# An eight-core two-layer transformer block: inputs of its first attention grouped, weight sums and folds moved

## The chip, the cores and the metric

One Trainium2 chip, all 8 cores, one program without communication between cores: each core computes 128 of the 1,024 rows of the output. The metric is the device time of one execution, in microseconds (us), of the slowest core.

## What is computed

Two gated layers over x (4 sequences of 256 tokens, 256 channels) with a context of 4 x 256 tokens, 64 channels. The change concerns the first layer: grouped-query attention of normalised x on the normalised context (16 query heads, 4 key/value heads of 16 channels, rotary positions, causal), and a ternary FFN whose weights are rounded to -1, 0, 1 by their mean absolute value.

```python
x = x + tanh(g_xattn[0]) * attention0(layernorm(x), ctx) @ w_out.T
x = x + tanh(g_ffn[0])   * bitffn(layernorm(x))       # weights ternary, activations 8 bit
x = x + tanh(g_xattn[1]) * latent_attention(layernorm(x), ctx)
x = x + tanh(g_ffn[1])   * mixture_of_64_experts(layernorm(x))

def _weight_quant(w):
    scale = 1.0 / jnp.clip(jnp.mean(jnp.abs(w)), EPS, None)
    return jnp.clip(jnp.round(w * scale), -1.0, 1.0) / scale
def _bitlinear(x, w, b):
    return jnp.einsum('bsd,hd->bsh', _act_quant(x), _weight_quant(w)) + b
```

The first four lines sum up the reference's body; the functions are cut from it.

## The kernel before, in words

Rows lie on 128 partitions. Every engine has a stream written out by hand, and named semaphores join them; nothing is scheduled by a compiler, so the order of a stream is the order of its code. An engine that waits holds all that stands behind it.

**Inputs.** SyncE (SP) and ScalarE issue DMAs on a queue each. SP's: x, two pieces of the constants (rotary tables for layer 0; identity and causal mask), w1, w2, w_out, eight transfers of fold weights (512 KB each), the rest of the constants and parameters, then query weights and experts. ScalarE's: ctx, and the early parameters (gates, q and k norm weights). Transfers run nearly without a break until 80 us.

**Start.** TensorE (PE) runs WARM["start"] filler matmuls (keep_clock, L832). VectorE computes the sums of squares of ctx, then the statistics of x; ScalarE takes roots; GpSimd scales, weights and rotates the keys into k_strips (L470 to L480), VectorE the queries into q_strips. PE turns both (L840, L844).

**First attention.** 16 heads in four sets of four (SETS). For a set s: scores (L861) in banks 0 to 3; maxima on VectorE (L1212, mask and negated maximum in one pass); exps on ScalarE (L625); turn_probs on PE (L872) into banks 4 and 5; evacuate_pT, the first half on VectorE (L1219), the second on ScalarE (L632); values(s) on PE (L892): the sums of the weights by a matmul with ones, then the weighted values. Two sets form a pair c; normalise_sets(c) on VectorE takes the reciprocal of the sums (L1226) and the product oT (L1228). After both, PE applies w_out (L928), and VectorE adds to x (L1258).

**Weight sums.** absolutes(n) on ScalarE (L640) and w2_absolutes(n) on VectorE (L1238) sum |w1| and |w2| by halves; weight_sum(n) on PE (L907) adds over partitions; weight_scale(n) on VectorE makes w_scale (L1243, L1244). GpSimd rounds w1 by it (L494), in halves, and ScalarE takes the signs into bf16 (L655). Behind the signs ScalarE loads the table for Sqrt (L570), then takes the root for the second norm (L562), which VectorE's step (L1268) waits for.

**Folds.** Products of weights for the latent attention, two for each of 8 head pairs (fold_keys L787, fold_output L796), 16 in all. FOLDED says how many are done at which point of PE's stream, FOLD_BANK in which PSUM bank, and FOLD_BY_DVE which are copied out by VectorE instead of ScalarE. Points and fillers (WARM) lie where PE would wait.

## Time and profile before

| | us |
|---|---|
| median of 3 runs (136.76 to 137.05) | 136.97 |
| the profiled execution, its own time | 136.68 |
| its span, first to last instruction, slowest core (3) | 134.9 |
| spans of the other cores | 134.2 to 134.7 |
| PE busy | 122.8 (91%) |
| VectorE busy | 87.3 (65%) |
| ScalarE busy | 79.0 (59%) |
| GpSimd busy | 42.3 (31%) |

The span is what the profile's positions count in; the execution's time has 1.8 us around it. Busy shares cover stages with different limits: fillers count as PE's work. The first layer takes the first 44 us; what a change there is worth is read from the waits of that stage, one engine's row against the next.

### The profile page before, as it was taken

How to read it: one execution, taken by the hardware profiler on the slowest of the kernel's cores; microseconds unless marked ns; L12 is line 12 of the kernel's file. 1: busy time of each engine (PE TensorE's matmuls, PEld its weight loads, DVE VectorE, ACT ScalarE, POOL GpSimd, SP SyncE). 2: the span in 40 equal slices, each digit the busy share in tenths (PEclk: the TensorE clock that was granted, in tenths of full speed). 3: DMA queues.
4: the chain of work that ended last, by engine and by line, in shares of the span. 5: the costliest groups of instructions: out<-in, count | busy, mean ns of one | idle time of the engine just before them, and what ended most of it. 6: DMA issues, size and time to landing. Idle time of an engine off the chain costs nothing.

```text
span 134.9 us, 2637 instructions; the slowest of 8 cores (134.2 to 134.9 us)
## 1 busy us (share of the span) xinstructions
PE 122.8 (91%) x904; PEld 86.1 (64%) x904; DVE 87.3 (65%) x209; ACT 79.0 (59%) x190; POOL 42.3 (31%) x78
## 2 busy tenths in 40 slices
PE   6997689997969679999999999789999999999992
PEld 2353467764455557767766666458688888888880
DVE  0844975699985346778877944037657877878521
ACT  4516898497569353665554462138568867777230
POOL 4380000603910014797897997020000000000000
PEclk9999999999999999999999999999999999999999
DMA  6899999999999999999999960000000000000001
GB/s 115 167 331 307 322 313 355 309 307 317 339 322 328 327 343 322 333 330 324 342 335 332 320 253 29 5 0 2 0 2 0 0 0 5 0 0 0 0 0 39
DMA packets 6476, 25.21 MB, mean 187 GB/s; under 512 B 1088, under 2 KB 1600, under 8 KB 6208
## 3 DMA queue, kind: packets, MB, share of 16 engines
q1 hardware_dynamic: 6048, 24.83, 57.0%
q10 hardware_dynamic: 416, 0.23, 0.9%
q8 instruction: 7, 0.11, 0.3%
q14 instruction: 5, 0.04, 0.1%
HBM read 24.92 MB, written 0.13 MB: 186 GB/s over the span
## 4 chain that ended last, share of the span: by engine, by line
PE 77%; DVE 11%; ACT 4%; POOL 3%; issue 3%; DVEq 0%; POOLq 0%
PE pair_bank L1115 17%; PE pair_bank L1140 10%; PE pair_bank L832 8%; PE pair_bank L994 4%; PE pair_bank L1069 3%; PE pair_bank L1005 3%; PE pair_bank L1060 3%; PE pair_bank L892 3%; PE pair_bank L1041 3%; PE pair_bank L1129 3%; PE pair_bank L1051 3%; PE pair_bank L787 2%; PE pair_bank L1008 2%; PE pair_bank L872 2%; PE pair_bank L1027 2%
## 5 line engine op out<-in xcount | busy, mean ns | idle before, releaser
L832 PE MATMUL pair_bank<-filler 128*128 128x512 bf16 x47 | 14.1, 451 | 1.3 <-POOL filler L454 1.3
L1389 DVE TENSOR_TENSOR act_u<-silu,pair_bank 128x256 f32<-128x256 f32 x16 | 6.7, 421 | 9.1 <-ACT silu L755 8.3
L536 POOL TENSOR_TENSOR own_cos<-own_cos,partner_sin 128x384 f32<-128x384 f32 x7 | 7.0, 997 | 17.5 <-DVE partner_sin L1326 17.5
L755 ACT ACTIVATE silu<-pair_bank,rstd 128x256 f32<-128x256 f32 (+1 forms) x17 | 7.8, 464 | 7.8 <-PE pair_bank L1115 7.7
L689 ACT ACTIVATE probs_all<-pair_bank,lneg 128x256 f32<-128x256 f32 x16 | 7.4, 470 | 7.3 <-DVE lneg L1334 7.3
L832 PEld LDWEIGHTS pair_bank<-filler 128*128 128x128 bf16 x47 | 5.1, 113 | 8.8 <-issue 4.7
L994 PE MATMUL pair_bank<-hT,query_raw 128*128 128x128 f32 x64 | 8.7, 279 | 1.2 <-DVE hT L1309 0.6
L994 PEld LDWEIGHTS pair_bank<-hT,query_raw 128*128 128x128 f32 x64 | 7.8, 192 | 1.7 <-issue 1.7
L368 POOL TENSOR_TENSOR own_low<-own_quads,w_high 128x256 fp32r<-128x256 f32 x12 | 8.8, 753 | 0.0
L570 ACT ACT_TABLE_LOAD x6 | 7.7, 1283 | 1.8 <-issue 1.7
L1323 DVE TENSOR_TENSOR own_cos<-pair_bank,c_sb 128x384 f32<-128x384 f32 x8 | 4.5, 558 | 6.4 <-PE pair_bank L1008 6.4
L765 ACT COPY actT<-pair_bank 128x256 f32<-128x256 f32 x16 | 6.0, 373 | 3.5 <-PE pair_bank L1129 2.4
L625 ACT ACTIVATE probs_all<-masked,negmax 128x256 f32<-128x256 f32 x16 | 6.8, 498 | 1.8 <-DVE negmax L1212 1.8
L1346 DVE COPY probsT_all<-pair_bank 128x512 f32<-128x512 f32 x8 | 5.5, 692 | 3.4 <-PE pair_bank L1051 3.4
L1212 DVE CUSTOM_DVE_ANT_0 masked<-pair_bank,c_sb 128x256 f32<-128x256 f32 x16 | 5.8, 421 | 2.7 <-PE pair_bank L861 2.7
L543 POOL TENSOR_SCALAR probs_all<-probs_all,linv 128x256 f32<-128x256 f32 x16 | 7.4, 476 | 0.5 <-DVE linv L1340 0.5
L1392 DVE TENSOR_TENSOR act_w<-act_u,comb 128x256 f32<-128x256 f32 x16 | 6.8, 425 | 0.5
L494 POOL TENSOR_SCALAR w_raw<-w_raw,w_scale 128x1024 f32<-128x1024 f32 x2 | 2.2, 1119 | 14.8 <-DVE w_scale L1244 14.8
L697 ACT COPY q_heads<-pair_bank 128x256 f32<-128x256 f32 x8 | 3.0, 372 | 6.3 <-PE pair_bank L994 6.3
L1069 PE MATMUL pair_bank<-mout,ctxT 128*128 128x256 f32 x16 | 5.5, 428 | 0.9 <-ACT ctxT L709 0.9
L1005 PE MATMUL pair_bank<-q_heads,query_raw 128*128 128x128 f32 x32 | 5.6, 296 | 0.9 <-DVE partner_sin L1326 0.9
L1334 DVE TENSOR_REDUCE lneg<-pair_bank 128x2 f32<-128x512 f32 x8 | 5.5, 690 | 1.0 <-PE pair_bank L1041 1.0
(237 smaller groups left out, 319.0 us busy)
## 6 DMA issues: line engine op xcount, KB each, us to landing
fold_raw<-experts SPq DMA_DIRECT2D x6, 768.0 KB, 26.5
fold_raw<-fold_w SPq DMA_DIRECT2D x8, 512.0 KB, 16.2
query_raw<-query_w SPq DMA_DIRECT2D x8, 448.0 KB, 19.1
own_quads<-experts SPq DMA_DIRECT2D x4, 768.0 KB, 20.6
query_raw<-experts SPq DMA_DIRECT2D x4, 768.0 KB, 18.8
w_raw<-w SPq DMA_DIRECT2D x2, 1024.0 KB, 10.1
w_raw<-experts SPq DMA_DIRECT2D x2, 768.0 KB, 20.6
par<-params SPq DMA_DIRECT2D x1, 640.0 KB, 21.3
```

The source lines that it names most:

```text
L368: return eng.tensor_tensor(quad_lo(q)[:, lo:hi], quad(q)[:, lo:hi], quad_hi(q).bitcast(F32)[:, lo:hi], ALU.subtract)
L536: nc.gpsimd.tensor_tensor(own_cos[p % 2][:], own_cos[p % 2][:], partner_sin[p % 2][:], ALU.add).then_inc(roped, 1)
L543: last = nc.gpsimd.tensor_scalar(probs[p % 4][:, j], probs[p % 4][:, j], linv[:, h:h + 1], 0.0, ALU.mult, ALU.add)
L570: nc.scalar.activation(table_warm[:, n:n + 1], ones[:, 0:1], func)
L689: last = nc.scalar.activation(probs[p % 4][:, j], bank[j][:, 0:T], ACT.Exp, bias=lneg[:, h:h + 1], accum_out=lsum[:, h:h + 1])
L755: nc.scalar.activation(silu[n % 2][:, 0:w], bank[n % 4][:, 0:w], ACT.Silu, scale=rstd[:]).then_inc(silu_done, 1)
L832: nc.tensor.matmul(free_bank, filler[:, 0:P], filler[:], start=True, stop=True)
L994: last = nc.tensor.matmul(bank[7][:, j * P:(j + 1) * P], wq[:, dk, j], hT[:, dk], start=(dk == 0), stop=(dk == KD - 1))
L1005: nc.tensor.matmul(bank[2][:, j * P:(j + 1) * P], w[:, j * P:(j + 1) * P], q[:, j], start=True, stop=True)
L1069: nc.tensor.matmul(bank[3][:, 0:D], ctxT[p % 2][:], mout[:, p], start=(p == 0), stop=(p == HP - 1)).then_inc(lout_done, 1)
L1115: last = nc.tensor.matmul(bank[n % 4][:, 0:w], h[:, k], src[:, k * w:(k + 1) * w], start=(i == 0), stop=(i == len(products) - 1))
L1140: last = nc.tensor.matmul(acc, actT[n % 2][:, c], quad(n - 1)[:, at:at + D], start=False, stop=(n == QUADS and c == 1))
```

## The change

In the first attention alone:

- *Transfers.* ctx and the k norm weights come in one (kin, 96 KB, ScalarE's queue); gates, q norm weights and layer 0's rotary tables in another (qin, 178 KB, second on SP's queue). The identity is issued by ScalarE, the causal mask by SP. Fold weights of pair 0 are issued ahead of w1, parameters of the FFN after pair 3.
- *Roots last.* GpSimd and VectorE multiply by weights and tables first and by the root of the variance last. VectorE takes statistics of x before those of ctx.
- *Sets.* ScalarE's weight sums of w1 stand behind its last exps (one before, one after its last copy), the folds of the sets are gone: folds 0 and 1 stand behind the first scores, fold 2 between the two halves of w_out's product, four at "norm" and five at "h1". For sets 2 and 3 PE does both sums before both values. weight_scale(0) on VectorE stands behind the second normalisation, w2's first sum before the first.
- *Fillers:* start 18 for 24, scores 1 for 4, attn 1 for 3, gelu 2 for 4. Folds by VectorE: 0, 5, 6, 9, 10, 11, 15.

```diff
-FOLDED = {"set 1": 1, "set 2": 2, "set 3": 4, "set 4": 5, "norm": 9, "h1": 12, "turned": 13, "y": 16}
+FOLDED = {"scores": 2, "attn": 3, "norm": 7, "h1": 12, "turned": 13, "y": 16}
 POINTS = list(FOLDED)
-FOLD_BANK = (7, 7, 7, 3, 4, 7, 5, 3, 4, 7, 6, 3, 1, 0, 6, 3)
-FOLD_BY_DVE = (7, 8, 9, 10, 13, 15)
-WARM = {"start": 24, "scores": 4, "attn": 3, "norm": 1, "gelu": 4, "y": 1, "router": 10}
+FOLD_BANK = (7, 6, 7, 3, 4, 5, 7, 6, 3, 7, 0, 1, 6, 3, 0, 6)
+FOLD_BY_DVE = (0, 5, 6, 9, 10, 11, 15)
+WARM = {"start": 18, "scores": 1, "attn": 1, "norm": 1, "gelu": 2, "y": 1, "router": 10}
...
             sp.dma_start(x_sb[:], x).then_inc(x_in, 16)
-            sp.dma_start(c_sb[:, 0:CONSTS_ROPE], consts[:, 0:CONSTS_ROPE]).then_inc(rope_in, 16)
-            sp.dma_start(c_sb[:, CONSTS_ROPE:CONSTS_EARLY], consts[:, CONSTS_ROPE:CONSTS_EARLY]).then_inc(c_in, 16)
+            sp.dma_start(qin[:], queries_in).then_inc(qin_in, 16)
+            sp.dma_start(c_sb[:, P:CONSTS_EARLY], consts[:, P:CONSTS_EARLY]).then_inc(causal_in, 16)
+            def fold_weights(p):
+                sp.dma_start(fold_raw[:, p * FW:(p + 1) * FW], fold_w[p]).then_inc(fold_in[p], 16)
+            fold_weights(0)
             sp.dma_start(w_raw[:, 0], w1).then_inc(w1_in, 16)
...
-            act.dma_start(ctx_sb[:], ctx.rearrange("(i p) d -> p i d", p=P)).then_inc(ctx_in, 16)
-            act.dma_start(par[:, 0:PARAMS_EARLY], params[:, 0:PARAMS_EARLY]).then_inc(par_in, 16)
+            act.dma_start(kin[:], keys_in).then_inc(kin_in, 16)
+            act.dma_start(c_sb[:, 0:P], consts[:, 0:P]).then_inc(ident_in, 16)
...
-            g.wait_ge(ctx_in, 16)
-            g.wait_ge(k_root, 1)
-            own(nc.gpsimd.tensor_tensor(kn[:], ctx_sb[:], rk[:, 1:].unsqueeze(2).broadcast_to([P, KT, DC]), ALU.mult))
-            g.wait_ge(par_in, 16)
-            own(nc.gpsimd.tensor_tensor(kn[:], kn[:], kw, ALU.mult))
-            g.wait_ge(rope_in, 16)
+            g.wait_ge(kin_in, 16)
+            own(nc.gpsimd.tensor_tensor(kn[:], ctx_sb, kw, ALU.mult))
+            g.wait_ge(qin_in, 16)
...
-            nc.gpsimd.tensor_tensor(k_strips[:, :, :, 0:HD], grouped(kr), grouped(ktmp), ALU.add).then_inc(kr_ready, 1)
+            g.wait_ge(k_root, 1)
+            for i in range(KT):
+                nc.gpsimd.tensor_scalar(k_strips[:, i, :, 0:HD], grouped(kr)[:, i], rk[:, 1 + i:2 + i], 0.0, ALU.mult, ALU.add
+                                        ).then_inc(kr_ready, 1)
...
-                if s in (1, 2):
-                    absolutes(s - 1)
+                if s == 0:
+                    copy_folds("scores")
+                if s == SETS:
+                    absolutes(0)
                 if s >= 1:
                     evacuate_pT(s - 1)
-                if s >= 2:
-                    copy_folds(f"set {s - 1}")
+            absolutes(1)
+            copy_folds("attn")
...
             scores(0)
-            keep_clock(WARM["scores"], bank[7])
+            folds("scores")
+            keep_clock(WARM["scores"], bank[5])
             scores(1)
...
-                if s == SETS - 1:
-                    pe.wait_ge(negmax_ready, QH)
-                    weight_sum(0)
                 if s + 2 < SETS:
                     scores(s + 2)
-                if s >= 1:
+                if 1 <= s < SETS - 1:
                     values(s - 1)
-                    folds(f"set {s}")
-            keep_clock(WARM["attn"], bank[1])
+            for part in range(2):
+                for s in (SETS - 2, SETS - 1):
+                    sums_or_values(s, part)
+            weight_sum(0)
             pe.wait_ge(wout_in, 16)
             for k in range(KD):
                 pe.wait_ge(oT_sb, k + 1)
                 last = nc.tensor.matmul(bank[1][:, 0:D], oT[:, k], wout_sb[:, k], start=(k == 0), stop=(k == KD - 1))
+                if k == 0:
+                    folds("attn")
+                    keep_clock(WARM["attn"], bank[5])
...
                 if s == SETS - 1:
                     normalise_sets(0)
-                    weight_scale(0)
                 evacuate_pT(s)
-            w2_absolutes(0)
+                if s == SETS - 2:
+                    w2_absolutes(0)
             normalise_sets(1)
+            weight_scale(0)
             w2_absolutes(1)
```

PE at the end of attention, before: from the turn of the last set (L872) on. Its rows are sums (one_strips) and values (v_strips) of a set, folds (fold_raw), weight sums (w_abs) and w_out's product.

```order
L872 MATMUL pair_bank<-c_sb,probs_all 128x128 x8
L907 MATMUL pair_bank<-w_abs,ones 128x1 x2
L892 MATMUL pair_bank<-probsT_all,one_strips 32x128 x8
L892 MATMUL pair_bank<-probsT_all,v_strips 32x128 x8
L787 MATMUL pair_bank<-fold_raw 128x128 x2
L796 MATMUL pair_bank<-fold_raw 64x256 x2
L892 MATMUL pair_bank<-probsT_all,one_strips 32x128 x8
L892 MATMUL pair_bank<-probsT_all,v_strips 32x128 x8
L787 MATMUL pair_bank<-fold_raw 128x128 x2
L832 MATMUL pair_bank<-filler 128x512 x3
L928 MATMUL pair_bank<-wout_sb,oT 128x256 x2
```

The same stretch of PE in the changed kernel:

```order
L889 MATMUL pair_bank<-c_sb,probs_all 128x128 x8
L905 MATMUL pair_bank<-probsT_all,one_strips 32x128 x16
L905 MATMUL pair_bank<-probsT_all,v_strips 32x128 x16
L928 MATMUL pair_bank<-w_abs,ones 128x1 x2
L947 MATMUL pair_bank<-wout_sb,oT 128x256
L801 MATMUL pair_bank<-fold_raw 128x128 x2
L849 MATMUL pair_bank<-filler 128x512
L947 MATMUL pair_bank<-wout_sb,oT 128x256
```

The weight sum of w1 has moved from before set 2's sums to behind all values, and three folds have left the stretch, while one other stands inside w_out's product.

VectorE, before, from the copy of set 2's turned probabilities (probsT_all) on; psum_inv and oT are a normalisation, w_abs a sum of w2, w_mean and w_scale the scale of w1:

```order
L1219 COPY probsT_all<-pair_bank 128x512
L1226 RECIPROCAL psum_inv<-pair_bank 128x128
L1228 TENSOR_TENSOR oT<-pair_bank,psum_inv 128x128
L1243 TENSOR_SCALAR w_mean<-pair_bank 128x1
L1244 RECIPROCAL w_scale<-w_mean 128x1
L1219 COPY probsT_all<-pair_bank 128x512
L1238 TENSOR_REDUCE w_abs<-w_raw 128x1
L1226 RECIPROCAL psum_inv<-pair_bank 128x128
L1228 TENSOR_TENSOR oT<-pair_bank,psum_inv 128x128
L1238 TENSOR_REDUCE w_abs<-w_raw 128x1
L1258 SCALAR_TENSOR_TENSOR x_sb<-pair_bank,tg,x_sb 128x256
```

VectorE in the changed kernel, same stretch:

```order
L1241 COPY probsT_all<-pair_bank 128x512
L1260 TENSOR_REDUCE w_abs<-w_raw 128x1
L1248 RECIPROCAL psum_inv<-pair_bank 128x128
L1250 TENSOR_TENSOR oT<-pair_bank,psum_inv 128x128
L1241 COPY probsT_all<-pair_bank 128x512
L1248 RECIPROCAL psum_inv<-pair_bank 128x128
L1250 TENSOR_TENSOR oT<-pair_bank,psum_inv 128x128
L1265 TENSOR_SCALAR w_mean<-pair_bank 128x1
L1266 RECIPROCAL w_scale<-w_mean 128x1
L1260 TENSOR_REDUCE w_abs<-w_raw 128x1
L1282 SCALAR_TENSOR_TENSOR x_sb<-pair_bank,tg,x_sb 128x256
```

The scale of w1 now follows the second normalisation instead of the first, and a sum of w2 stands before the first.

ScalarE, before, from the second weight sum of w1 (L640) to the activation behind the Sqrt table (L570); ternary are the signs:

```order
L640 ACTIVATE qk_room,w_abs<-w_raw 128x1024
L632 COPY probsT_all<-pair_bank 128x512
L611 COPY qk_room<-pair_bank 128x256
L625 ACTIVATE probs_all<-masked,negmax 128x256 x4
L632 COPY probsT_all<-pair_bank 128x512
L611 COPY mout<-pair_bank 128x256
L632 COPY probsT_all<-pair_bank 128x512
L611 COPY qk_room<-pair_bank 128x256
L611 COPY mout<-pair_bank 128x256
L655 ACTIVATE ternary<-w_raw,unround 128x1024 x2
L570 ACT_TABLE_LOAD
L570 ACTIVATE table_warm<-ones 128x1
```

ScalarE in the changed kernel, from its copy of set 1 on:

```order
L645 COPY probsT_all<-pair_bank 128x512
L638 ACTIVATE probs_all<-masked,negmax 128x256 x4
L645 COPY probsT_all<-pair_bank 128x512
L653 ACTIVATE qk_room,w_abs<-w_raw 128x1024
L645 COPY probsT_all<-pair_bank 128x512
L653 ACTIVATE qk_room,w_abs<-w_raw 128x1024
L624 COPY qk_room<-pair_bank 128x256
L670 ACTIVATE ternary<-w_raw,unround 128x1024 x2
L584 ACT_TABLE_LOAD
L584 ACTIVATE table_warm<-ones 128x1
```

Both weight sums now stand behind the last exponentials, around the last copy, and one copy of a fold instead of four stands before the signs.

## Rows read from the trace of the kernel before

**Rows 1.** Cores: span and mean granted clock of TensorE.

```profile
core 3: 134.9 us, clock 1.000
...
core 7: 134.2 us, clock 0.999
```

**Rows 2.** Timeline of core 3's start: start us, us, engine, line, what, [wait <- by].

```profile
1.30 8.13 PE L832 MATMUL pair_bank<-filler 128*128 128x512 bf16 x24 [1.30 <-POOL filler L454]
...
5.86 0.70 POOL L472 TENSOR_TENSOR kn<-kn,par 128x128 f32<-128x128 f32 x1 [0.90 <-DMA par<-params]
...
6.82 2.12 PEld L832 LDWEIGHTS pair_bank<-filler 128*128 128x128 bf16 x10 [0.28 <-issue]
...
7.88 0.52 POOL L480 TENSOR_TENSOR k_strips<-kr,ktmp 128x128 f32<-128x128 f32 x1
...
9.27 0.38 PE L840 MATMUL pair_bank<-c_sb,k_strips 128*128 128x128 f32 x2
```

**Rows 3.** Timeline of PE's start on core 7.

```profile
8.58 0.41 PE L840 MATMUL pair_bank<-c_sb,k_strips 128*128 128x128 f32 x2 [0.47 <-POOL k_strips L480]
```

**Rows 4.** Timeline of core 3, attention and ternary FFN.

```profile
12.77 0.71 PE L861 MATMUL pair_bank<-keysT,qT 32*128 32x256 f32 x8 [0.61 <-DVE negmax L1212]
...
15.63 1.04 ACT L640 ACTIVATE qk_room<-w_raw 128x1024 f32<-128x1024 f32 x1
...
17.24 0.08 DVE L1212 DVE_READ_ACCUMULATOR2_ANT negmax<- 128x1 f32 x1
...
17.29 0.66 PE L872 MATMUL pair_bank<-c_sb,probs_all 128*128 128x128 f32 x4 [0.91 <-ACT probsT_all L632]
...
18.65 0.42 DVE L1212 CUSTOM_DVE_ANT_0 masked<-pair_bank,c_sb 128x256 f32<-128x256 f32 x1 [0.73 <-PE pair_bank L861]
...
19.53 0.71 PE L787 MATMUL pair_bank<-fold_raw 128*128 128x128 f32 x4
...
22.19 0.96 DVE L1226 RECIPROCAL psum_inv<-pair_bank 128x128 f32<-128x128 f32 x1 [0.79 <-PE pair_bank L892]
...
24.57 2.22 POOL L494 TENSOR_SCALAR w_raw<-w_raw,w_scale 128x1024 f32<-128x1024 f32 x2 [14.79 <-DVE w_scale L1244]
24.98 1.21 DVE L1238 TENSOR_REDUCE w_abs<-w_raw 128x1 f32<-128x1024 f32 x1
...
26.62 2.19 ACT L655 ACTIVATE ternary<-w_raw,unround 128x1024 bf16<-128x1024 f32 x2
...
28.82 1.28 ACT L570 ACT_TABLE_LOAD   x1
...
29.51 0.48 DVE L1258 SCALAR_TENSOR_TENSOR x_sb<-pair_bank,tg,x_sb 128x256 f32<-128x256 f32 x1 [0.15 <-PE pair_bank L928]
...
30.12 0.20 ACT L570 ACTIVATE table_warm<-ones 128x1 f32<-128x1 f32 x1
...
31.61 0.21 DVE L1268 TENSOR_SCALAR step<-maxc,guard 128x1 f32<-128x1 f32 x1
...
38.55 1.06 PE L955 MATMUL pair_bank<-c_sb,pre 128*128 128x128 f32 x8 [1.06 <-DVE pre L1294]
...
41.19 0.48 DVE L1302 SCALAR_TENSOR_TENSOR x_sb<-pair_bank,hdeq,x_biased 128x256 f32<-128x256 f32 x1 [0.55 <-PE pair_bank L964]
```

**Rows 5.** DMA issues of cores 3, 1 and 0, one each: size, us to landing.

```profile
par<-params ACTq DMA_DIRECT2D x1, 162.0 KB, 4.5
...
par<-params ACTq DMA_DIRECT2D x1, 162.0 KB, 4.8
...
c_sb<-consts SPq DMA_DIRECT2D x1, 192.0 KB, 6.6
```

**Rows 6.** Landings of w_raw's four transfers (w1, w2, two experts), core 3.

```profile
DMA to landing us min/median/max: 8.6/15.3/22.0
```

**Rows 7.** Timeline of ScalarE on core 3, head of the latent attention.

```profile
47.94 0.62 ACT L723 CAST hi_first<-own_quads 128x512 fp32r<-128x512 f32 x1 [0.19 <-DMA own_quads<-experts]
...
52.00 0.27 ACT L703 COPY q_pair<-pair_bank 128x128 f32<-128x128 f32 x1 [1.84 <-PE pair_bank L1027]
```

More of the change, by code:

```diff
@@ L236, in flamingo_core @@
         qk_high, mout_high = sb("qk_high", [P, 3 * GW], F32R), sb("mout_high", [P, HP * D], F32R)
-        x_sb, ctx_sb = sb("x_sb", [P, D]), sb("ctx_sb", [P, KT, DC])
+        x_sb, kin, qin = sb("x_sb", [P, D]), sb("kin", [P, KINW]), sb("qin", [P, QINW])
+        ctx_sb = kin[:, 0:KT * DC].rearrange("p (i d) -> p i d", d=DC)
         c_sb, par = sb("c_sb", [P, CONSTW]), sb("par", [P, PARW])
@@ L254, in param @@
         def param(name):
-            at, w = pars[name]
-            return par[:, at:at + w]
+            for table, room in ((pars, par), (kins, kin), (qins, qin)):
+                if name in table:
+                    at, w = table[name]
+                    return room[:, at:at + w]
         ident = const("ident")
@@ L426, in _ @@
             sp.dma_start(wout_sb[:], wout).then_inc(wout_in, 16)
-            for p in range(HP):
-                sp.dma_start(fold_raw[:, p * FW:(p + 1) * FW], fold_w[p]).then_inc(fold_in[p], 16)
+            for p in range(1, 4):
+                fold_weights(p)
+            sp.dma_start(par[:], params).then_inc(par_in, 16)
+            for p in range(4, HP):
+                fold_weights(p)
             sp.dma_start(c_sb[:, CONSTS_EARLY:], consts[:, CONSTS_EARLY:]).then_inc(c2_in, 16)
-            sp.dma_start(par[:, PARAMS_EARLY:], params[:, PARAMS_EARLY:]).then_inc(par2_in, 16)
             for p in range(HP):
@@ L661, in _ @@
             warm(ACT.Sqrt)
-            copy_folds("set 4")
             act.wait_ge(b_var, 1)
@@ L815, in folds @@
                         pe.wait_ge(negmax_ready, QH)
-                    if FOLD_BANK[n] == 6:
+                    if FOLD_BANK[n] == 6 and point == "scores":
+                        pe.wait_ge(qT_sb_act, 1)
+                    elif FOLD_BANK[n] == 6:
                         pe.wait_ge(aT_sb, 1)
@@ L873, in turn_probs, with sums_or_values @@
                 last.then_inc(pT_ready, 1)
-            def values(s):
+            def sums_or_values(s, part):
                 c, n = divmod(s, 2)
@@ L904, in weight_sum @@
                 pe.wait_ge((w_abs_act, w_abs_dve)[n], 2)
+                if n == 1:
+                    pe.wait_ge(w_scale_ready, 1)
                 for half in range(2):
                     at = 2 * n + half
-                    last = nc.tensor.matmul(bank[1 + n][:, 0:1], ones[:], w_abs[:, at:at + 1], start=(half == 0), stop=(half == 1))
+                    last = nc.tensor.matmul(bank[2][:, n:n + 1], ones[:], w_abs[:, at:at + 1], start=(half == 0), stop=(half == 1))
                 last.then_inc(w_sum_ready, 1)
@@ L1457, in laid_out @@
     consts = [shape_constants(h) for h in range(HALVES)]
+    queries, kw = rows(f["g_xattn"], f["g_ffn"], f["L0_xattn_q_norm_w"]), rows(f["L0_xattn_k_norm_w"])
+    by_row = lambda a: a.reshape(KT, P, DC).transpose(1, 0, 2).reshape(P, -1)
     return [{"x": c(f["x"][core // HALVES, core % HALVES * P:(core % HALVES + 1) * P]),
-             "ctx": c(f["ctx_512"][core // HALVES]), "consts": consts[core % HALVES], **every} for core in range(CORES)]
-ARGS = ("x", "ctx", "consts", "params", "wout", "w1", "w2", "fold_w", "query_w", "shared", "experts")
+             "keys_in": np.concatenate([f["ctx_512"][core // HALVES].reshape(KT, P, DC).transpose(1, 0, 2).reshape(P, -1), kw], 1),
+             "queries_in": np.concatenate([queries, consts[core % HALVES][1]], 1),
+             "consts": consts[core % HALVES][0], **every} for core in range(CORES)]
+ARGS = ("x", "keys_in", "queries_in", "consts", "params", "wout", "w1", "w2", "fold_w", "query_w", "shared", "experts")
 def kernel(**inputs):
```

115 lines of the change are left out of this document (60 added, 55 removed).

## The prediction

> **What bounds the kernel now.** I read the cores first: the slowest, core 3, spans 134.9 us, core 7 134.2 [rows 1]. Then the timeline of the start on both. TensorE (PE) starts the first real work, the turning of the keys (L840), at 9.27 us on core 3, with no wait in front of it: the 24 filler matmuls end there, the last ten of them in 2.12 us [rows 2]. On core 7 it starts at 8.58 and waits for GpSimd's k_strips [rows 3]. Span less that start is 134.9 - 9.27 = 125.6 on core 3 and 134.2 - 8.58 = 125.6 on core 7. So the 0.7 us between these cores is the start, and what the start wins comes out at the end one for one.
>
> Behind it the timeline of attention and the ternary FFN [rows 4] shows three things. ScalarE's weight sum (L640, 1.04 us) stands before its copy of the turned probabilities, and PE's next turn waits 0.91 us for that copy. Folds (L787, up to 0.71 us each) stand on PE between one set's values and the next set's turn. And w_scale opens a second chain beside attention: GpSimd rounds w1 (2.22 us from 24.57), ScalarE takes signs (2.19 us from 26.62), then loads a table (1.28 us from 28.82). It ends just before VectorE wants the root, so step (31.61) follows x_sb (29.51) after 2.10 us without a long wait.
>
> **The change, part by part.** Times are of core 3; "A" is the start of L840 (L857 in the changed kernel).
>
> *Start.* Six fillers fewer, of the short kind: 6 x 2.12/10 = 1.27 us, so they end at 8.00 and GpSimd's chain can decide A. From par's landing it takes 5.86 to 8.40 = 2.54 us [rows 2]. In the new order the product with the k weights comes before that (it wants kin alone); left are the cosine product, two sine products, an addition and two scalings of 64 columns each: less 0.78 for L472 with its gap, plus 0.59 for the addition (L480 and a gap), plus 0.08 for the scaling in two pieces, 2.43. VectorE's chain for q keeps its number of passes. The statistics of x and of the keys swap places, and the k root comes later; but GpSimd now has that root and waits 0.90 us more for par (L472), and in the new order it wants it last. When does qin (178 KB, second on SP's queue) land? The nearest row is par, 162 KB, second on ScalarE's queue: 4.5 us after issue on core 3, 4.8 on core 1; the far one is c_sb, 192 KB, third on SP's queue, 6.6 us on core 0 [rows 5]. I take par, alike in size and place: issue at 1.15 and 4.8 on the worst core give 5.95, and **A = 8.4 on the slowest core, -0.87**. The ends: -1.27 (landing by 5.6, fillers decide) and +1.0 (landing 1.15 + 6.6 = 7.75, A = 10.2).
>
> The Trainium skill (DMA: Bandwidth & Descriptors, Anatomy of one DMA) fits a transfer by a fixed 2.0 us plus bytes over 436 GB/s, 2.4 us for qin. By that rule qin is in at 3.6 us, the fillers decide, A = 8.0 and the kernel takes 135.2. The trace speaks against it, with 4.5 us for the smaller par.
>
> *Two folds behind the first scores.* PE spends four fillers there and still waits 0.61 us for the maxima before the second scores at 12.77 [rows 4]. It has 4 x 0.21 + 0.61 = 1.5 us; two folds at 0.71 and one filler at 0.21 are 1.6: 0.1 lost at most. The cover is fold 0's data. w1 (1 MB) lands 8.6 us after its issue [rows 6], at 10.7; half the bytes in its place, behind transfers that land by some 7 us, come near 9, and PE wants them at 10.3. Were fold 0 as late as w1, 0.4 us would be lost. VectorE's copy of fold 0 (0.4) lies in its wait for the second scores.
>
> *Weight sums out of the sets.* Without L640 in front, ScalarE's copy of set 0 comes 1.04 us sooner and PE's 0.91 us wait goes. Late next are VectorE's maxima of set 2, which end at 17.32 now [rows 4]: the scores of set 3 cannot start before them, and the maxima of set 3 follow these scores by 0.78. These now start at 18.65 and would start at 17.32 - 0.87 + 0.05 + 0.78 = 17.28: -1.37, of which the start is 0.87, so this part brings 0.50. The two folds (0.6 each on the chain) leave the path between sets: -1.2. PE's turn of the last set ends 2.5 to 2.6 us sooner, near 21.1.
>
> *But VectorE's queue has grown.* It has copied set 2 at 17.28 + 1.47 + 0.69 = 19.45. Behind that now stand the w2 sum (L1238, 1.21), the first reciprocal and product (0.96 + 0.3), and only then its copy of set 3 (0.69): 22.6. PE's sums of set 3 wait for that copy: 23.25. The second reciprocal and product end at 24.6 (as sums go ahead, the values' 1.0 us lies beside the reciprocal), and weight_scale(0), now behind them, at 25.0. ScalarE's two weight sums (1.14 each) end near 22.9, in time. **w_scale is 0.5 us later than now** (24.5), although attention is ahead.
>
> *The w1 chain.* GpSimd starts at 25.1 and has its halves at 26.2 and 27.3. ScalarE begins the signs at 26.25: now it begins 0.93 us after the first half (24.57 + 1.11 to 26.62), since copies of folds hold it; that is gone. 2.19 for the signs make 28.45; 1.30 for the table, 0.1 each for the warm activation, guard and root, and 0.2 until the last is done: 30.2. PE and VectorE wait by then: values until 24.2, weight sum 0.34, half of L928 0.5, fold 0.71, filler 0.21, the other half 0.5: x_sb starts near 26.5 instead of 29.51, and VectorE would be ready for step 2.1 later, at 28.6. **Step moves from 31.61 to 30.23, -1.38**; the other 1.6 us won by attention become a new wait of VectorE for ScalarE's root. The folds of "norm" end near 29.3, so PE waits too, some 1.7 us.
>
> The Trainium skill (ScalarE: Activation LUTs, What ACT_TABLE_LOAD costs) adds a drain of 1.38 us to the load at every switch of set. With it the root would come at 31.6 and nothing be gained. The trace does not agree: signs end at 28.81, the load runs from 28.82 to 30.10, and the next activation starts at 30.12 [rows 4].
>
> *Behind it.* Five folds and two fillers instead of three and four ("h1") are 2 x 0.6 - 2 x 0.21 = 0.8 us more on PE, inside the 1.06 us that it waits before L955; one copy more of VectorE (0.4) lies in its 0.55 us wait before L1302 [rows 4]. The first expert transfer lands at 47.94 whatever comes before, as the queue is full; ScalarE waits 0.19 us for it now and would wait 1.6. The wait behind it is 1.84 us long [rows 7], and hides this.
>
> *Sum:* -1.38 against the profiled execution's own 136.68 (span 134.9 and 1.8 around it): 135.3. That execution lies 0.29 below the median of the three runs, 136.97, so the median comes to **135.6**.
>
> **The rivals.**
> - *Fillers decide* (qin by 5.6 on every core): A = 8.0, step -1.77, 135.2. For it: the skill's rule. Against: par on core 1. I count it with the forecast, 0.62 together.
> - *qin late.* Both chains now hang on one transfer, larger than the one it replaces. Each 0.1 us beyond 5.95 costs 0.1 at the end; up to 7.3 it eats the gain (135.6 to 136.9), 0.12. **The slower case** is a landing beyond 7.3: at core 0's c_sb, A = 10.2, the sum is -1.77 + 2.2 = +0.4, 137.4. For: c_sb's row. Against: par's. 0.05.
> - *TensorE's clock falls to its lower level*, 1.2 GHz, in the new wait before the turn of a_rnd, where fillers and folds stood back to back. The first 14 fillers, before the clock rose, took 0.43 us instead of 0.21 [rows 2]. L938, L945 and two to five folds at half pace are 2.6 to 4.3 us more, 0.7 of it hidden: 137.5 to 139.2. The mean granted clock of core 3 is 1.000 [rows 1], with PE waits of up to 1.1 us. 0.05.
> - *The last sets win less*: fold 0 late, or the chain of copies on VectorE longer than its parts: 136.0 to 136.8, 0.10.
> - *More gain*, if set 3's copy does not stand behind 2.5 us of other work as I read it: w_scale near 24, 134.2 to 134.7, 0.06.
>
> **How the numbers follow.** A measurement of this kernel can tell about 0.2% (0.27 us) from no change. Faster: forecast and first rival 0.62, 0.10 of late qin, 0.08 of less in the sets, more gain 0.06, together 0.86. Same: the ends of the two middle cases, 0.04. Slower: landing beyond 7.3 and the clock, 0.10. The range 134.7 to 136.6 leaves out most of "more gain", the end of late qin and both slower cases.
>
> **What would show it.** L857 near 8.4 on the slowest core, behind k_strips, not fillers; the maxima of set 3 from 17.3; w_scale near 25.0; signs from 26.2, with no gap to the table load; x_sb near 26.5, and a wait of VectorE for the root of about 1.6 us before step; granted clock 1.0 throughout; span less the start of L857 near 125.1. The prediction is wrong if w_scale comes before 24.3 or step follows maxc at once, if L857 starts after 9.3, or if the clock's row has a slice below 9.

## The result, and the profile after

The changed kernel takes 137.82 us (median of 20 runs), the kernel before 136.88 in the same 20 rounds; the ratio is **1.005, with a 95% interval of 1.003 to 1.007**: slower by half a per cent, where 135.6 was forecast. The ratio and the counts of cores below leave out executions more than 1.5% above the fastest of their kernel, three of these 20 among them; the two medians of all 20 would give 1.007. Its profiled execution took 137.70, with a span of 135.9 on core 3.

Spans and mean granted clock of each core, changed kernel:

```profile
core 1: 135.3 us, clock 0.987
core 2: 134.3 us, clock 1.000
core 3: 135.9 us, clock 0.975
core 4: 133.4 us, clock 1.000
```

In the kernel before, cores 3 and 7 stood at 134.9 and 134.2 with the clock at 0.999 or 1.000 [rows 1]. Now core 4, at full clock, is 0.8 faster than anything there, and six of the eight have a clock of 0.987 or less. The page of core 3 shows where: no slice of its clock was below 9 before.

```profile
PEclk9999999996589999999999999999999999999999
```

Timeline of core 3, start of the changed kernel (start us, us, engine, line, what, [wait <- by]):

```profile
4.50 0.45 POOL L484 TENSOR_TENSOR kr<-kn,qin 128x128 f32<-128x128 f32 x1 [0.67 <-DMA qin<-queries_in]
...
6.50 0.96 POOL L493 TENSOR_SCALAR k_strips<-kr,rk 128x64 f32<-128x64 f32 x2
...
7.07 0.78 PE L857 MATMUL pair_bank<-c_sb,k_strips 128*128 128x128 f32 x2 [0.37 <-POOL k_strips L493]
...
8.67 0.71 PE L878 MATMUL pair_bank<-keysT,qT 32*128 32x256 f32 x8 [0.39 <-DVE qT L1222]
```

PE's first scores (L878) come at 8.67; over the eight cores their mean is 9.05, against 10.10 before. The start wins 1.06 us, 0.2 more than forecast.

The same core's last sets and ternary FFN:

```profile
16.35 0.42 DVE L1234 CUSTOM_DVE_ANT_0 masked<-pair_bank,c_sb 128x256 f32<-128x256 f32 x1 [0.23 <-PE pair_bank L878]
...
21.58 0.64 PE L905 MATMUL pair_bank<-probsT_all,one_strips 128*32 128x128 f32 x16 [0.65 <-DVE probsT_all L1241]
...
22.04 0.71 PE L905 MATMUL pair_bank<-probsT_all,v_strips 128*32 128x128 f32 x17
...
23.54 0.64 PE L905 MATMUL pair_bank<-probsT_all,v_strips 128*32 128x128 f32 x15 [0.79 <-issue]
...
24.94 0.16 DVE L1266 RECIPROCAL w_scale<-w_mean 128x1 f32<-128x1 f32 x1
...
26.38 0.48 DVE L1282 SCALAR_TENSOR_TENSOR x_sb<-pair_bank,tg,x_sb 128x256 f32<-128x256 f32 x1 [0.16 <-PE pair_bank L947]
26.42 2.19 ACT L670 ACTIVATE ternary<-w_raw,unround 128x1024 bf16<-128x1024 f32 x2 [0.31 <-POOL w_raw L508]
...
28.63 1.28 ACT L584 ACT_TABLE_LOAD   x1
...
29.92 0.20 ACT L584 ACTIVATE table_warm<-ones 128x1 f32<-128x1 f32 x1
...
30.42 0.21 DVE L1292 TENSOR_SCALAR step<-maxc,guard 128x1 f32<-128x1 f32 x1 [1.82 <-ACT rstd L576]
...
31.33 0.69 PE L960 MATMUL pair_bank<-c_sb,a_rnd 128*128 128x128 f32 x2 [1.77 <-DVE a_rnd L1295]
...
32.61 1.89 PE L967 MATMUL pair_bank<-ternary,aT 128*128 128x512 bf16 x4 [0.59 <-DVE aT L1301]
...
39.57 1.04 PE L977 MATMUL pair_bank<-c_sb,pre 128*128 128x128 f32 x8
```

The step comes at 30.42 against 31.61 [rows 4], and yet the turn of the gelus (L977) comes at 39.57 against 38.55. Two things happen on the way. Within the 32 matmuls of the last values PE stands still for 0.79 us with no releaser ("issue"): the profile names nothing that it waits for. Start to end the 32 take 2.14 us (22.04 to 24.18). On core 6 of the same run they take 1.06, without a gap, so the stall costs core 3 1.08 us:

```profile
22.53 1.06 PE L905 MATMUL pair_bank<-probsT_all,v_strips 128*32 128x128 f32 x32
```

The other thing: behind PE's wait of 1.77 us the four matmuls of L967 take 1.89 us. The windows of core 3, beside those of core 4 (window, length, PE busy, number, granted clock, DMA share, GB/s), show why:

```profile
core 3: us, PE busy (x), PEclk, DMA share, GB/s
30.00:32.00 2.00, 0.67 (x2) 0.84 1.02 334
32.00:34.00 2.00, 1.41 (x5) 0.50 0.98 301
34.00:36.00 2.00, 2.00 (x8) 0.50 1.00 362
36.00:38.00 2.00, 2.00 (x9) 0.50 1.00 323
```

```profile
core 4: us, PE busy (x), PEclk, DMA share, GB/s
30.00:32.00 2.00, 0.44 (x2) 1.00 0.94 294
32.00:34.00 2.00, 1.83 (x10) 1.00 0.94 319
34.00:36.00 2.00, 2.00 (x16) 1.00 1.02 332
```

A granted 0.50 is 1.2 GHz, the lower level. Core 4 waited as long, and kept 2.4 GHz:

```profile
31.02 0.44 PE L960 MATMUL pair_bank<-c_sb,a_rnd 128*128 128x128 f32 x2 [1.77 <-DVE a_rnd L1295]
32.17 1.04 PE L967 MATMUL pair_bank<-ternary,aT 128*128 128x512 bf16 x4 [0.71 <-DVE aT L1301]
...
37.04 1.06 PE L977 MATMUL pair_bank<-c_sb,pre 128*128 128x128 f32 x8 [0.26 <-DVE pre L1318]
```

From L960 to L977 core 4 takes 6.02 us, core 3 (0.975) 8.24, core 1 (0.987) 7.17: a fall of the clock costs 1.1 or 2.2 us, depending on how long it lasts. All eight cores waited 1.76 or 1.77 us, and six fell; nothing in these rows tells the two others from them. The metric is the slowest of eight.

### The profile page after: what moved, and what is told of

Its sections match the earlier page's. It is cut to its first block, busy times and chain, and to the rows that moved or that the text cites. A ratio compares the mean times of both kernels' runs of the same rounds, so it can differ in the third digit from the quotient of the medians.

```text
span 135.9 us, 2611 instructions; the slowest of 8 cores (133.4 to 135.9 us)
## 1 busy us (share of the span) xinstructions
PE 122.4 (90%) x891; PEld 85.7 (63%) x891; DVE 87.2 (64%) x209; ACT 78.8 (58%) x189; POOL 42.7 (31%) x79
## 4 chain that ended last, share of the span: by engine, by line
PE 65%; issue 14%; POOL 6%; DVE 5%; ACT 4%; DMA 2%; SPq 0%; POOLq 0%; DVEq 0%; ACTq 0%
PE pair_bank L1137 17%; PE pair_bank L1162 10%; PE pair_bank L1016 4%; PE pair_bank L1091 3%; PE pair_bank L1027 3%; PE pair_bank L1082 3%; PE pair_bank L810 3%; PE pair_bank L1063 3%; PE pair_bank L1151 3%; PE pair_bank L1073 3%; DMA qin<-queries_in 2%; PE pair_bank L801 2%; PE pair_bank L849 2%; PE pair_bank L1030 2%; PE pair_bank L1049 2%
## 5 line engine op out<-in xcount | busy, mean ns | idle before, releaser
L849 PE MATMUL pair_bank<-filler 128*128 128x512 bf16 x34 | 9.9, 427 | 1.3 <-POOL filler L467 1.3
L849 PEld LDWEIGHTS pair_bank<-filler 128*128 128x128 bf16 x34 | 3.5, 108 | 6.4 <-issue 3.0
L801 PEld LDWEIGHTS pair_bank<-fold_raw 128*128 128x128 f32 x32 | 4.9, 216 | 3.0 <-issue 3.0
```

What stands on the lines that cost most here:

```text
L801: last = nc.tensor.matmul(dst[:, f * P:(f + 1) * P], lat(p, "wqr")[:, f * P:(f + 1) * P], lat(p, "wkr"), start=True, stop=True)
L849: nc.tensor.matmul(free_bank, filler[:, 0:P], filler[:], start=True, stop=True)
```

## The experiments

The theory: the start and the sets gain nearly what was worked out, and PE's new wait before the turn of a_rnd lets the clock fall. The rivals: the wait is harmless and the loss lies elsewhere (the stall in the values, the folds), or the start makes the clock fall. The table counts the cores of all runs compared; "full" is a mean granted clock of 0.995 or more. Each ratio is to the kernel before in the same rounds, whose median lay between 136.8 and 137.0 us each time. shift24 and start_again below are one profiled execution each.

| kernel | ratio to before (95%) | cores | full | mean span, full | below |
|---|---|---|---|---|---|
| before (first batch) | | 224 | 98% | 134.6 | 136.7 |
| changed | 1.005 (1.003 to 1.007) | 136 | 27% | 133.7 | 134.8, 135.9 |
| fill9 | 0.996 (0.993 to 1.000) | 80 | 100% | 133.9 | |
| table_first | 0.996 (0.993 to 1.000) | 88 | 49% | 133.4 | 134.2 |
| before_wait | 1.015 (1.009 to 1.021) | 48 | 48% | 136.5 | 136.4, 138.5 |
| start_alone | 0.998 (0.994 to 1.002) | 88 | 82% | 133.6 | 135.2 |
| sets_alone | 1.016 (1.012 to 1.021) | 48 | 15% | 134.5 | 136.1, 137.3 |
| table2 | 0.985 (0.981 to 0.988) | 40 | 100% | 132.2 | |
| both | 0.990 (0.985 to 0.994) | 64 | 89% | 132.2 | 134.2 |
| t2fold | 0.983 (0.977 to 0.989) | 48 | 100% | 132.6 | |
| both2 | 0.983 (0.977 to 0.988) | 48 | 100% | 132.4 | |
| scale_first | 0.985 (0.983 to 0.987) | 24 | 100% | 132.0 | |

(Two numbers in the last column: cores at 0.98 to 0.995, and below that.)

### fill9: the wait filled

```diff
-WARM = {"start": 18, "scores": 1, "attn": 1, "norm": 1, "gelu": 2, "y": 1, "router": 10}
+WARM = {"start": 18, "scores": 1, "attn": 1, "norm": 9, "gelu": 2, "y": 1, "router": 10}
```

> The changed kernel with nine filler matmuls instead of one behind the folds of "norm" (8 x 0.21 = 1.7 us more work of PE, all of it inside the 1.77 us that PE of core 3 waits before the turn of a_rnd, L960). Theory (the clock fell in that wait): with the wait filled the granted clock of every core stays at its upper level from 30 to 38 us, as core 4's did; all spans come near core 4's 133.4, and the slowest is 134.2 at most, so the kernel takes about 136.0 us, 0.985 to 0.99 of the changed kernel and 0.993 of the kernel before. Rival (the wait costs nothing, the 0.5% are lost elsewhere, by the stall in the values at 23.5 or by later folds): the clock's row looks the same or PE is as late at L977 as now (39.6), and the time stays at 137.8 or rises by what the fillers push.

Measured: all 80 cores at full clock, and the loss has turned into a small gain, whose interval just stays below 1. (In one more execution, not in the table, one core fell: 0.987 and 136.4 us.) Core 3, PE's windows:

```profile
30.00:32.00 2.00, 1.48 (x7) 1.00 0.97 300
32.00:34.00 2.00, 1.78 (x10) 1.00 1.03 333
34.00:36.00 2.00, 2.00 (x16) 1.00 1.02 332
```

This settles the first rival: eight matmuls that compute nothing make the kernel 0.9% faster (1.005 to 0.996). The size was off: 0.4% below the kernel before, not 0.7%. The mean span is 133.9 against 134.6, so 0.7 us are won and not the 1.4 of the sum. Most of the rest is the stall, which is still there: 0.50 to 1.08 us on cores 2, 4 and 6, and on the others the 32 matmuls take 1.30 to 1.49 us instead of 1.06. Timeline of core 2:

```profile
24.09 0.64 PE L905 MATMUL pair_bank<-probsT_all,v_strips 128*32 128x128 f32 x15 [0.79 <-issue]
```

### before_wait: the wait in the kernel before

```diff
-            own(nc.vector.tensor_scalar(xn[:], x_sb[:], mv[:, 0:1], None, ALU.subtract))
+            for _ in range(5):
+                own(nc.vector.tensor_scalar(xn[:], x_sb[:], mv[:, 0:1], None, ALU.subtract))
```

> The kernel before, with the subtraction of the mean behind the ternary FFN's step (xn, L1264) done five times instead of once: 4 x 0.4 = 1.6 us more on VectorE's chain to the step, in which PE has nothing to do (it repeats the same result). Theory (an idle PE of 1.6 us or more lets the clock fall on most cores): the granted clock falls to 0.50 on several cores between 31 and 38 us, and the kernel is slower by the 1.6 us and by 1 to 2.5 us more: 139.5 to 141, ratio to the kernel before 1.019 to 1.03. Rival (the wait itself is harmless): the clock's row stays as it is and the kernel takes 138.5, ratio 1.012, or less where later waits absorb some of it.

Measured: each theory got half. The wait of 1.6 to 1.8 us makes the clock fall on 52% of the cores (2% without it), so the wait alone is enough for it, with nothing else of the change. But the cores hit once are no slower than the rest (136.4 and 136.5), only the two hit for longer are (138.5): the kernel lost the 1.9 us of the repeats and little more. The reason stands in core 0's timeline:

```profile
34.18 0.44 PE L938 MATMUL pair_bank<-c_sb,a_rnd 128*128 128x128 f32 x2 [1.78 <-DVE a_rnd L1272]
...
40.20 1.06 PE L955 MATMUL pair_bank<-c_sb,pre 128*128 128x128 f32 x8 [1.06 <-DVE pre L1295]
```

With three folds at "h1" PE has 1.06 us to spare before the gelus' turn, about what one fall costs. Core 3 of this run fell, waited for nothing there and needed 6.36 us from L938 to L955 instead of core 0's 6.02, 0.34 more. The change's five folds use that time up (core 4 above waits 0.26). So the second half of the loss is where folds were moved to: I had counted these as hidden, which they are at full clock only.

### table_first and table2: a shorter wait

```diff
+            warm(ACT.Sqrt)
             signs(0, 1, 0, HID)
             signs(0, 2, HID, KD * HID).then_inc(wq_ready, 1)
-            warm(ACT.Sqrt)
```

> The changed kernel with the warm activation, and so the load of Sqrt's table (1.28 us), ahead of the signs of w1 instead of behind them. ScalarE waits 3.7 us for GpSimd's rounding there (L624, 25.73), so the load is hidden. Theory: the root is ready 1.3 us sooner (28.8 instead of 30.1), the step comes near 29.1 instead of 30.42, PE's wait before the turn of a_rnd shrinks from 1.77 to 0.4 us and the clock does not fall there; the slowest span is 132.6 to 133.2 and the kernel takes 134.5 to 135.1 us. If a gap of 0.4 us is still enough for the clock, the slowest span is about 134.6 (1.3 less than the changed kernel). If Sign does not lie in the loaded table, two more loads come in and nothing is won.

Measured: less than half of what was expected. The step comes 0.6 us sooner on the mean of the cores (29.92 for 30.53) and not 1.3, and the kernel takes 136.7 us and not 134.5 to 135.1. ScalarE's timeline on core 1:

```profile
25.39 0.37 ACT L624 COPY qk_room<-pair_bank 128x256 f32<-128x256 f32 x1 [3.73 <-PE pair_bank L801]
25.78 1.28 ACT L584 ACT_TABLE_LOAD   x1
...
27.18 2.17 ACT L670 ACTIVATE ternary<-w_raw,unround 128x1024 bf16<-128x1024 f32 x2
```

I had misread the queue: the wait of 3.7 us stands in front of the copy of fold 2, and the load behind that copy is not in it. PE's wait shrank to 1.34 us, and still 51% of the cores fell. So the load goes ahead of that copy too, with three fillers at "norm":

```diff
             absolutes(1)
+            warm(ACT.Sqrt)
             copy_folds("attn")
...
             signs(0, 2, HID, KD * HID).then_inc(wq_ready, 1)
-            warm(ACT.Sqrt)
```

> The changed kernel with the load of Sqrt's table right behind ScalarE's last weight sum (21.7 to 22.7 us), ahead of the copy of fold 2 as well, and three fillers for one at "norm". In the run where the load stood behind that copy, ScalarE waited 3.7 us in front of the copy and the load was only half hidden (signs from 27.18 instead of 26.28, step at 29.64). Theory: signs begin at 26.3 again, the root comes at 28.7, the step at 28.9 to 29.0 against 30.4 in the changed kernel, PE's wait before the turn of a_rnd is below 0.3 us and no core's clock falls; mean span 132.6, slowest 133.4, so 135.0 to 135.4 us, ratio to before 0.986 to 0.989. If the clock falls all the same with the wait closed, the wait was not its cause.

Measured: 1.5% faster than before, at full clock on all 40 cores, a little better than expected. Core 1:

```profile
22.84 1.28 ACT L584 ACT_TABLE_LOAD   x1
...
26.66 2.19 ACT L671 ACTIVATE ternary<-w_raw,unround 128x1024 bf16<-128x1024 f32 x2 [0.31 <-POOL w_raw L508]
...
28.85 0.19 ACT L576 ACTIVATE rstd<-var_eps 128x1 f32<-128x1 f32 x1
...
29.14 0.21 DVE L1292 TENSOR_SCALAR step<-maxc,guard 128x1 f32<-128x1 f32 x1 [0.30 <-ACT rstd L576]
```

### start_alone and sets_alone: the two halves of the change

start_alone is the kernel before with the new transfers, roots last and 18 fillers; sets_alone has the old start with 24 fillers and the rest of the change.

```diff
-WARM = {"start": 24, "scores": 4, "attn": 3, "norm": 1, "gelu": 4, "y": 1, "router": 10}
+WARM = {"start": 18, "scores": 4, "attn": 3, "norm": 1, "gelu": 4, "y": 1, "router": 10}
```

```diff
-WARM = {"start": 24, "scores": 4, "attn": 3, "norm": 1, "gelu": 4, "y": 1, "router": 10}
+WARM = {"start": 24, "scores": 1, "attn": 1, "norm": 1, "gelu": 2, "y": 1, "router": 10}
```

> The kernel before with the start of the change alone: grouped transfers, roots last, fold weights of pair 0 ahead of w1, 18 fillers instead of 24; sets, folds and weight sums as before. The turn of the keys starts between 7.1 and 8.2 us on all cores as in the changed kernel, against 8.6 to 9.3. Theory (start wins one for one, and the wait before the turn of a_rnd stays short, so the clock holds): 0.9 to 1.2 us off the slowest core, 135.7 to 136.1 us, ratio 0.991 to 0.994. Rival (the chain through w_scale hangs on the landing of w1 or on something else than the start): less than 0.4 us won. If the clock falls here too, although the wait has not grown, it is not the wait that lets it fall.

> The kernel before with the start as it was (separate transfers, roots first, 24 fillers; only the fold weights of pair 0 are issued ahead of w1) and all the rest of the change: folds and weight sums out of the sets, the last two sets' sums ahead of their values. Theory (the sets' part opens PE's wait of 1.8 us before the turn of a_rnd, and that wait lets the clock fall; PE's stall inside the values also belongs to the new order of its program): some 70% of the cores show a clock of 0.987 or less, their spans are 1 to 2 us longer than those of the rest, and the kernel is slower than before by what the change as a whole loses plus the gain of the start: 138.3 to 139, ratio 1.010 to 1.015. Rival (the clock falls because of the start, through 18 fillers or the phase of the stages): the cores stay at 1.000 and the time is 136.5 to 137, ratio 0.997 to 1.000.

Measured: the cores at full clock tell the halves apart without the clock: 134.6 before, 133.6 with the start, 134.5 with the sets (seven cores only). The start wins its 1.0 us one for one; the sets' part wins nothing even at full clock. On top of that 85% of the cores of sets_alone fell, so it loses 1.6%, slightly more than expected. What I had not expected is start_alone: 18% of its cores fall too, at 1.6 us each, in 10 of 11 runs the slowest core among them, and the start's 0.7% shrink to 0.2%, inside the uncertainty. None fell in its profiled execution; a second profile of the same kernel shows it:

> The kernel with the start alone once more, for one look. 18% of its cores had a clock of 0.987 and spans 1.6 us longer, but none in the profile that was taken. If one shows it now: theory (the clock falls behind an idle stretch of PE) puts the fall behind one of its longest waits, before the turn of the keys (up to 1.35 us on core 2) or before the turn of the gelus (1.06 us, as in the kernel before, where 2% of the cores show it). The first would mean that 18 fillers are too few for this start, and would cost about 1.6 us through attention; in the changed kernel with nine fillers at "norm", whose start is the same, 0 of 80 cores show it, which speaks for the second.

Measured: three cores fell (0, 1 and 4), and in neither place. Core 0, PE's windows and its timeline:

```profile
14.00:16.00 2.00, 1.30 (x12) 1.00 0.99 315
16.00:20.00 4.00, 3.69 (x45) 0.60 1.01 343
```

```profile
11.79 0.71 PE L874 MATMUL pair_bank<-keysT,qT 32*128 32x256 f32 x8 [0.61 <-DVE negmax L1225]
...
14.09 0.71 PE L874 MATMUL pair_bank<-keysT,qT 32*128 32x256 f32 x8 [0.56 <-DVE negmax L1225]
...
16.30 0.70 PE L885 MATMUL pair_bank<-c_sb,probs_all 128*128 128x128 f32 x4 [0.91 <-ACT probsT_all L645]
```

It falls in the sets, behind the wait of 0.91 us that the weight sum causes [rows 4], which follows several shorter ones. The kernel before has the same waits and falls on 2% of its cores. Why the earlier start makes it 18% stays open; no run here separates it. In the changed kernel that wait is gone, and with nine fillers none of the 80 cores falls.

The Trainium skill (TensorE: Matmul & The Clock Gate, A second HAM failure mode: psum-queue depth-cycling) says that an engine which idles briefly but often between groups of matmuls can swing between its two levels. This trace agrees as far as one fall goes: waits of 0.4, 0.6, 0.6 and 0.9 us in 7 us, and a granted clock of 0.60 in the next window; it does not swing back and forth.

### shift24: the stall in the values

```diff
-WARM = {"start": 18, "scores": 1, "attn": 1, "norm": 1, "gelu": 2, "y": 1, "router": 10}
+WARM = {"start": 24, "scores": 1, "attn": 1, "norm": 9, "gelu": 2, "y": 1, "router": 10}
```

> The changed kernel with 24 fillers at the start instead of 18 and nine at "norm" (so that no wait opens there): a look at PE's stall in the values of the last sets, for which no releaser shows (up to 1.06 us, always behind the 17th of 32 matmuls). Theory (it hangs on the position in PE's program, as when its instructions have to be fetched): six instructions, or twelve with their weight loads, come ahead of it, and the stall moves up by as many, to stand behind the 5th to the 11th matmul of the values, or at another place of the sets. Rival (it hangs on the data or on the values' operands): it stays behind the 17th.

Measured, timeline of PE on core 0:

```profile
22.90 0.61 PE L905 MATMUL pair_bank<-probsT_all,v_strips 128*32 128x128 f32 x12
24.53 0.85 PE L905 MATMUL pair_bank<-probsT_all,v_strips 128*32 128x128 f32 x20 [1.02 <-issue]
```

Behind the 12th and not the 17th, on each of the five cores that stalled here (0.22 to 1.02 us); sets_alone, which also has 24 fillers, stalls behind the 12th as well. The stall hangs on the place in PE's program, which speaks for instructions that are fetched late.

The traces say more. The profile has DMA queues of kind "instruction", and on one of them (q8) a single transfer of 16 KB runs in this stretch on every core. Its end, beside the starts of the last matmul ahead of the stall's place and of the next one (us):

| kernel, core | transfer ends | last matmul ahead | next matmul | between the two |
|---|---|---|---|---|
| changed, 6 | 21.50 | 22.97 | 22.98 | 0.01 |
| changed, 3 | 22.16 | 22.48 | 23.54 | 1.06 |
| shift24, 0 | 23.19 | 23.23 | 24.53 | 1.30 |
| both, 7 | 21.11 | 22.55 | 22.58 | 0.03 |
| both, 2 | 23.32 | 22.68 | 24.76 | 2.08 |

In the ten kernels with the new order of the sets, 64 of 80 cores have a gap of 0.2 us or more there, and the matmul behind it starts 0.88 to 1.60 us after the transfer's end, 1.39 on the mean. On the eight cores where PE came 1.44 us or more after that end there is no gap. From the first scores to this place PE takes the same 13.8 us on cores 3 and 6 of the changed kernel, while over the eight cores the transfer starts 11.5 to 12.9 us behind them: within one kernel its time, and not PE's, makes the stall long or short. That it carries the very instructions behind the gap is inferred from the queue's kind and the place; what delays it no run here separates.

### both, t2fold, both2, scale_first: what an earlier PE gets

In both, VectorE copies the last set's probabilities before it normalises sets 0 and 1, and "norm" has two fillers:

```diff
-                if s == SETS - 1:
-                    normalise_sets(0)
                 evacuate_pT(s)
+                if s == SETS - 1:
+                    normalise_sets(0)
```

> The same (table ahead, two fillers at "norm"), and VectorE copies the last set's probabilities before the first normalisation instead of behind it (the second reciprocal has a place of its own for that). In the changed kernel VectorE takes the reciprocal and product of sets 0 and 1 first (1.2 us) and PE waits 0.65 us for the copy. Theory: PE's sums of set 3 start 0.55 us sooner, behind ScalarE's half of the copy, w_scale and x_sb move by as much, the step comes at 28.3 to 28.5; mean span 132.1, slowest 132.9: 134.5 to 134.9 us, ratio 0.982 to 0.985. Rival: behind the step something else ends last (expert transfers, the folds), and the 0.5 us come out as less than 0.2.

Measured: 0.990, no better than table2's 0.985 and not the 0.982 to 0.985 expected. PE waits 0.19 us for the last set's copy instead of 0.65, reaches the values 0.5 us sooner and stalls for longer, and on core 2 the clock falls behind the stall:

```profile
24.76 0.64 PE L905 MATMUL pair_bank<-probsT_all,v_strips 128*32 128x128 f32 x15 [1.81 <-issue]
```

```profile
24.00:26.00 2.00, 1.24 (x20) 0.96 0.96 304
26.00:28.00 2.00, 2.00 (x7) 0.50 1.03 387
```

The two cores of that profile with stalls of 1.40 and 1.81 us fell, those with 0.70 to 1.26 did not. Two kernels then put fold 2 in front of the values, in table2 (t2fold) and in both (both2):

```diff
                 for s in (SETS - 2, SETS - 1):
                     sums_or_values(s, part)
+                if part == 0:
+                    folds("attn")
```

> The faster kernel with the table ahead (134.8), with fold 2 moved on PE from between the halves of w_out's product to between the last sets' sums and values. PE's work stays the same; what changes is how fast it runs through its program in front of the point where it stalls (behind the 17th of the last 32 matmuls with 18 fillers, behind the 12th with 24). Theory (the instructions behind that point arrive late when PE gets there fast): with 0.6 us and few instructions put in front, the stall shrinks by up to 0.6 us on each core, mostly to nothing, and since the step there hangs on w_scale, the mean core gains 0.2 to 0.4 us: slowest span 132.7, time 134.4 to 134.8, ratio to before 0.982 to 0.985. Rival (the stall's length is fixed whatever is in front): it keeps 0.2 to 0.8 us on four or five cores, and the kernel loses up to the 0.6 us that the values now come later.

> The same move of fold 2 in the kernel where VectorE also copies the last set's probabilities first. There PE reached the values 0.6 us sooner and stalled longer, 0.7 to 1.81 us on six cores, and on the two with 1.40 and 1.81 us the clock fell. Theory: fold 2 takes 0.6 us of that stall, what is left is below 1.2 us and no core's clock falls; mean span 131.9 and slowest 132.6, so 134.2 to 134.6 us, ratio 0.980 to 0.984, the fastest so far. Rival: the stall stays as it is, and with it the fall of the clock on one core in ten: 135.7, as before the move.

Measured: in t2fold the stall is small, and in both2 it is 0.29 to 1.13 us on six cores, with no core below full clock. It now stands behind the 13th of the 32, for the fold's four matmuls have come ahead. In t2fold the 32 take 1.08 us on two cores and 1.28 to 1.58 on the others; core 7:

```profile
23.60 1.58 PE L905 MATMUL pair_bank<-probsT_all,v_strips 128*32 128x128 f32 x32
```

But the mean span rises to 132.6 and 132.4: from the first scores to w_scale it takes 16.3 us in both, 0.8 more than table2's 15.6, as the values come later, and PE waits 0.42 us more in front of the second weight sum. The last one starts from both, with three fillers at "norm", and puts the weight sum there instead, which w_scale waits for:

```diff
+                if part == 0:
+                    weight_sum(0)
-            weight_sum(0)
...
                 own(nc.vector.reciprocal(psum_inv[:, c * P:(c + 1) * P], sums_place(c)))
+                if c == 1:
+                    weight_scale(0)
```

> The kernel with the table ahead and VectorE's last copy ahead of the first normalisation (135.75, where the stall in the values grew to 1.81 us and the clock fell on 11% of the cores), with the weight sum of w1 on PE between the last sets' sums and values, and weight_scale(0) on VectorE between the second reciprocal and its product; three fillers at "norm". w_scale then no longer waits for the values. Theory: PE waits there for ScalarE's second weight sum (ready at 22.4) and adds its own 0.34 us, so it reaches the stall's place 0.7 us later and the stall shrinks by as much, below 1.2 us, and no clock falls; w_scale comes near 23.4 instead of 24.0 to 24.6, the root leaves the chain to the step, and VectorE's own chain behind the values (maxc at 27.7 to 28.2) sets it at 28.0 to 28.4. Mean span 131.9, slowest 132.7: 134.3 to 134.7 us, ratio to before 0.981 to 0.984. Rival: the chain behind the values is no earlier, because the stall only moves, and the mean span stays at 132.2 or above, 134.8 or more.

Measured: listed stalls of 0.26 to 0.27 us on three cores, w_scale at 23.24 to 23.83, the step at 28.05 to 28.95, mean span 132.0. The intervals of table2, t2fold, both2 and scale_first overlap: four kernels 1.5 to 1.7% faster than before and, by the two ratios, some 2% faster than the change, among which these runs do not choose. Only scale_first rests on as few as three executions.

## Why the prediction was wrong, step by step

- *Start, A = 8.4 on the slowest core:* sign right, size low. The keys' turn starts at 7.06 to 8.17; qin lands 3.0 to 4.4 us after its issue, not 4.8, so the rival "fillers decide" was nearer. The Trainium skill (DMA: Bandwidth & Descriptors, Anatomy of one DMA) gives 2.4 us by its fit, which it states for transfers issued by GpSimd; qin is issued by SyncE. The trace lies between that and par's row, from which I had argued. Not all of it comes through: A moves by 1.34 us on the mean of the cores, the first scores by 1.06. On six cores 1.52 to 1.88 us lie between the two instead of 1.2, as PE waits for the second piece of the keys or for the queries, a term that the sum did not have.
- *Two folds behind the first scores:* right. From first to second scores core 3 takes 2.29 us before (10.48 to 12.77) and after (8.67 to 10.96).
- *Weight sums out of the sets:* right. From the first scores to the maxima of set 3 it takes 7.68 us against 8.17, 0.49 less; forecast 0.50.
- *VectorE's queue, w_scale 0.5 later:* right in mechanism. From first scores to w_scale it is 13.83 us before and 15.19 on core 6, which has no stall: 1.36 more, as worked out (0.5 and the 0.87 of the start).
- *The w1 chain and the new wait for the root:* the mechanism is right: VectorE waits 1.82 us for the root (1.6 forecast), PE 1.77 (1.7). That x_sb at 26.38 (26.5) and the step at 30.42 (30.23) agree on core 3 is luck: its first scores came 0.94 us sooner than forecast (10.48 - 0.87 = 9.61), and the stall took 1.08 back. The signs end at 28.61, the load starts at 28.63, the next activation at 29.92: here too, no drain.
- *What was missing:* the stall in the values, listed with 0.24 to 1.06 us on six of eight cores. From first scores to step it takes 21.13 us before and 20.65 on core 6, which has no stall (forecast 30.23 - 9.61 = 20.62), but 21.48 as the mean of the eight. The stall takes 0.83 on the mean, and of a gain of 0.48 a loss of 0.35 is left. The sum put this term at nothing. For these reasons, and the clock's, span less the start of L857, forecast as 125.1, is 125.4 on core 4 and 126.7 to 128.8 on the others.
- *The step that failed:* "granted clock 1.0 throughout". The rival that names the fall in this very wait, with 137.5 to 139.2 us, had a chance of 0.05. I had held against it that PE waits of up to 1.1 us left the mean clock at 1.000 [rows 1]. But the sum itself made a wait of 1.7, longer than any of the trace before, with the 0.7 us before L967 right behind it, and took away the 1.06 us that could have hidden the slow folds. The rival's own price was too high, 1.1 to 2.2 us for 1.9 to 3.6; that the total falls into its range is because the stall cost the rest. Of the 2.2 us between 135.6 and 137.8 fill9, with the wait filled, gives 1.3 back. The sign that the prediction itself named for being wrong, a slice of the clock's row below 9, is there: 6, 5, 8.

## What to carry to other kernels

Where a change turns PE's work into a wait, the wait is no free slack: ask what the clock does behind it, and whether the work behind it can run at half pace without being late. On eight cores a fall on one core in five is a fall of nearly every run (10 of 11 in start_alone), so count the cores and not the median core. Fill such a wait, or better, shorten it: the load of a table belongs ahead of the instruction in whose wait it is to hide, and that means ahead of everything queued in front of it. Where an engine stands still and the profile names no releaser, look at the instruction queues, and give a critical stretch the time that they take.
